# Score shift in two query chunks, and score pieces handed out in thirds between the other image's maxima

## What was changed

`shift` is issued per query chunk: chunk 0 once its 16 maxima blocks are read, chunk 1 when all are. `PIECES` is reordered so that the four pieces of chunk 0 come first. The scores' PE generator yields after each head pair's weights and after the values, so three turns per piece. The tile `pt` alternates by piece, `pv` has one copy per image, and each chunk of it is saved as soon as its pieces are done. One string replaces three, so that scores of image 1 (z) begin in the turns in which its last maxima (y) are taken.

```diff
-MEMORY_TURN = "omm" + "ppppqppq" + "xxxxq" * 4 + "x" * 6 + "d"
-SCORE_TURN = "u" + "x" * 6 + "s" + "sxx" * 18 + "ssst"
-SCORE_TURN2 = "sa" + "ssa" * 3 + "ssr" * 2 + "sr" * 8 + "sssw"
+ATTENTION_TURN = ("omm" + "ppppqppq" + "xxxxq" * 4 + "xxd" + "x" * 8 + "u" + "x" * 15 +
+                  "sysyu" + "syysysy" * 7 + "t" + "syysysy" + "sysysy" + "sysysys" + "zyzt" +
+                  "zz" + "za" + "zzzza" * 2 + "zza" + "zzzzr" * 2 + "zzr" * 5 + "rrrw")
-PIECES = [(kb, q0, q1) for kb in range(NT)
-          for q0, q1 in (((kb * TP, 448), (448, TOK)) if kb < 4 else ((kb * TP, TOK),))]
+PIECES = [(kb, kb * TP, 448) for kb in range(4)] + [(kb, max(448, kb * TP), TOK) for kb in range(NT)]
+EARLY_PIECES = 4
+EARLY_FILLS = 4 * NH
-        pv = sb("pv", [128, TOK])
+        pv = each("pv", [128, TOK])
-        SHIFT_BANK = [6, 4]
+        SHIFT_BANK = 6
...
             def residual():
-                pool.wait_ge(S["smax_read"], 1)
+                pool.wait_ge(SP[1]["qkl_ready"], 2)
...
             def shift(i):
-                pe.wait_ge(S["max_ready"], i + 1)
-                if not i:
-                    pe.wait_ge(S["rest_saved"], 2 * OWN)
                 for c, (t0, t1) in enumerate(CHUNKS):
+                    if c == 0:
+                        pe.wait_ge(S["smax_read"], FILLS * i + EARLY_FILLS)
+                    else:
+                        pe.wait_ge(S["max_ready"], i + 1)
+                    if i:
+                        pe.wait_ge(S["pv_saved"], c + 1)
+                    else:
+                        pe.wait_ge(S["rest_saved"], 2 * OWN)
                     for t in range(t0, t1):
...
                     last.then_inc(S["mxt_ps"], 1)
-                yield
+                    yield
             def scores(i):
-                if i:
-                    pe.wait_ge(S["exp_done"], 22)
-                def weights(n):
+                def weights(n, hp):
                     kb, q0, q1 = PIECES[n]
...
+                    m = 22 * i + 2 * n + hp
+                    if n == 0:
+                        pe.wait_ge(S["mrow_act"], 4 * i + 2 * hp + 2)
+                    if n == EARLY_PIECES:
+                        pe.wait_ge(S["mrow_dve"], 4 * i + 2 * hp + 2)
+
+                    if m >= 2:
+                        pe.wait_ge(S["exp_done"], m - 1)
+                    else:
+                        pe.wait_ge(S["smax_read"], FILLS)
...
-                weights(0)
-                yield
-                if i:
-                    pe.wait_ge(S["pv_saved"], 2)
-                for n in range(1, len(PIECES) + 1):
+                for n in range(len(PIECES) + 1):
                     if n < len(PIECES):
-                        weights(n)
-                    yield
-                    values(n - 1)
-                    yield
+                        for hp in range(2):
+                            weights(n, hp)
+                            yield
+                    if n:
+                        values(n - 1)
+                        yield
...
(ScalarE)
             def scores(i):
+                def saved(c, pieces):
+                    act.wait_ge(S["pv_ps"], 11 * i + pieces)
+                    copy(pv[i][:, tok_cols(c)], P[:, 6 + c, 0:width(c)]).then_inc(S["pv_saved"], 1)
                 for n, (kb, q0, q1) in enumerate(PIECES):
...
+                    if 11 * i + n >= 2:
+                        act.wait_ge(S["pv_ps"], 11 * i + n - 1)
+                    for hp in range(2):
...
+                        nc.scalar.activation(pt[0:TP, (11 * i + n) % 2, 2 * hp:2 * hp + 2, q0:q1],
...
+                        yield
+                    if n == EARLY_PIECES + 1:
+                        saved(0, EARLY_PIECES)
                     if n:
                         yield
-                act.wait_ge(S["pv_ps"], 11 * i + 11)
-                if i:
-                    act.wait_ge(S["yn_ready"], 2 * i)
-                for c in range(2):
-                    copy(pv[:, tok_cols(c)], P[:, 6 + c, 0:width(c)]).then_inc(S["pv_saved"], 1)
+                saved(1, len(PIECES))
```

More of the change, by code:

```diff
@@ L280, in vit_block @@
         qk = [silu_1[0:QK, :], silu_2[0:QK, :]]
-        qk_sin = [yn[0:QK, :], pv[0:QK, :]]
+        qk_sin = [yn[0:QK, :], pv[1][0:QK, :]]
         early_room.close()
@@ L322, in second_pass @@
         def second_pass(recall, memory, prepare, residual, maxima, shift, scores, after, route, spread, experts, finish):
-            in_turn(MEMORY_TURN, o=recall(), m=memory(), p=prepare(0), q=prepare(1), d=residual(), x=maxima(0))
-            in_turn(SCORE_TURN, u=shift(0), s=scores(0), x=maxima(1), t=shift(1))
-            in_turn(SCORE_TURN2, s=scores(1), a=after(0), r=route(0), w=spread(0))
+            in_turn(ATTENTION_TURN, o=recall(), m=memory(), p=prepare(0), q=prepare(1), d=residual(), x=maxima(0), u=shift(0),
+                    s=scores(0), y=maxima(1), t=shift(1), z=scores(1), a=after(0), r=route(0), w=spread(0))
             in_turn(EXPERT_TURN, e=experts(0), a=after(1), r=route(1), v=spread(1))
@@ L622, in scores @@
                             pool.wait_ge(S["exp_done"], i * 22 + 2 * n + hp + 1)
-                            d = pt[0:TP, kb % 2, 2 * hp:2 * hp + 2, kb * TP:(kb + 1) * TP]
+                            d = pt[0:TP, (11 * i + n) % 2, 2 * hp:2 * hp + 2, kb * TP:(kb + 1) * TP]
                             nc.gpsimd.affine_select(out=d, in_=d, compare_op=ALU.is_ge, fill=0.0, base=0,
@@ L944, in prepare @@
                 yield
-                yield
+                if not i:
+                    yield
                 yield
@@ L1007, in shift @@
                     for t in range(t0, t1):
-                        last = mm(P[64:96, SHIFT_BANK[i] + c, (t - t0) * TP:(t - t0 + 1) * TP], mx[i][:, t, :],
+                        last = mm(P[64:96, SHIFT_BANK + c, (t - t0) * TP:(t - t0 + 1) * TP], mx[i][:, t, :],
                                   ident[0:TP, 0:TP], start=True, stop=True)
                     last.then_inc(S["mxt_ps"], 1)
-                yield
+                    yield
             def scores(i):
-                if i:
-                    pe.wait_ge(S["exp_done"], 22)
@@ L1018, in weights @@
-                def weights(n):
+                def weights(n, hp):
                     kb, q0, q1 = PIECES[n]
[L1021 to L1034, removed]
+                    m = 22 * i + 2 * n + hp
[5 more added lines that the diff above has]
+                        pe.wait_ge(S["exp_done"], m - 1)
+                    else:
+                        pe.wait_ge(S["smax_read"], FILLS)
+                    for j in range(2):
+                        first_q = min(q0, q1 - LEAST)
+                        last = mm(P[0:TP, (m % 2) * 2 + j, 0:q1 - first_q], kx[i][:, hp, kb * TP:(kb + 1) * TP],
+                                  qx[i][:, 2 * hp + j, first_q:q1], start=True, stop=True)
+                    last.then_inc(S["st_ps"], 1)
@@ L1042, in values @@
                         pe.wait_ge(S["diag_done"], 14 * i + 2 * kb + 2)
-                    c = q0 >= 448
+                    c = n >= EARLY_PIECES
                     for h in range(NH):
                         last = mm(P[32 * h:32 * h + 32, 6 + c, q0 - 448 * c:q1 - 448 * c], v1[i][:, kb, h // 2, :],
-                                  pt[0:TP, kb % 2, h, q0:q1], start=(kb == 0), stop=(kb == (6 if c else 3)))
+                                  pt[0:TP, (11 * i + n) % 2, h, q0:q1], start=(kb == 0), stop=(kb == (6 if c else 3)))
                     last.then_inc(S["pv_ps"], 1)
-                weights(0)
-                yield
-                if i:
-                    pe.wait_ge(S["pv_saved"], 2)
-                for n in range(1, len(PIECES) + 1):
-                    if n < len(PIECES):
-                        weights(n)
-                    yield
-                    values(n - 1)
-                    yield
+                for n in range(len(PIECES) + 1):
+                    if n < len(PIECES):
+                        for hp in range(2):
+                            weights(n, hp)
+                            yield
+                    if n:
+                        values(n - 1)
+                        yield
             def after(i):
@@ L1065, in after @@
                 if not i:
-                    pe.wait_ge(S["mrow_act"], 4 * OWN)
-                    pe.wait_ge(S["mrow_dve"], 4 * OWN)
+                    pe.wait_ge(S["smax_read"], FILLS * OWN)
                 pe.wait_ge(S["pv_saved"], 2 * i + 2)
                 for c in range(2):
-                    mm(P[:, DEN_BANK[i] + c, 0:width(c)], con[:, C_DEN:C_DEN + 128], pv[:, tok_cols(c)], start=True,
+                    mm(P[:, DEN_BANK[i] + c, 0:width(c)], con[:, C_DEN:C_DEN + 128], pv[i][:, tok_cols(c)], start=True,
                        stop=True).then_inc(S["den_ps"], 1)
@@ L1378, in shift @@
                 for h in range(NH):
-                    nc.scalar.activation(qx[i][64:96, h, tok_cols(0)], P[64:96, SHIFT_BANK[i], 0:width(0)], ACT.Copy,
```

(35 more changed lines are left out.)

## What the kernel has to compute

```python
scores = jnp.einsum('bhtd,bhsd->bhts', q, k) / jnp.sqrt(jnp.float32(HD))
causal = jnp.tril(jnp.ones((Tx, Tx), dtype=bool))
scores = jnp.where(causal[None, None], scores, jnp.float32(-1e+30))
att = jax.nn.softmax(scores, axis=-1)
y = jnp.einsum('bhts,bhsd->bhtd', att, v).transpose(0, 2, 1, 3).reshape(Bx, Tx, Cx)
x = x + y @ wo.T
```

## Where the time went without the edit

| what | value |
|---|---|
| median of 3 runs | 345.26 us (343.85 to 345.73) |
| the profiled execution, its own time | 344.99 us |
| its span on the slowest core (core 3) | 343.2 us |
| spans of the 8 cores | 338.6 to 343.2 us |
| PE busy | 290.8 us (85%) |
| DVE / ACT / POOL busy | 214.4 / 188.5 / 43.7 us |
| mean granted TensorE clock, core 3 | 0.924 |

### Its profile

The page is one execution under the profiler, slowest core; times in us unless marked ns, Lnnn a source line. Parts: engine busy times, 40 slices in busy tenths (PEclk is TensorE's granted clock), DMA queues, the critical chain, the costliest instruction groups (busy, mean ns, idle before and its releaser), DMA issues.

```text
span 343.2 us, 8978 instructions; the slowest of 8 cores (338.6 to 343.2 us)
## 1 busy us (share of the span) xinstructions
PE 290.8 (85%) x3772; PEld 178.0 (52%) x3772; DVE 214.4 (62%) x503; ACT 188.5 (55%) x361; POOL 43.7 (13%) x66
## 2 busy tenths in 40 slices
PE   2787679899999997787679789969887997999996
PEld 1242136666766666424566545545445655565563
DVE  1246837888888886546499637744556667645452
ACT  1399775777766772157345234558566473534441
POOL 8001200000000000060020001112320311211211
PEclk9999789999999999789658559999999998999999
DMA  6999100000000000000000000000000000010000
GB/s 150 285 268 184 27 0 7 4 4 4 4 4 4 5 5 4 0 2 0 0 1 0 2 0 1 2 0 0 3 1 2 1 2 0 0 25 0 0 14 13
DMA packets 4377, 8.81 MB, mean 26 GB/s; under 512 B 2512, under 2 KB 3152, under 8 KB 4208
## 3 DMA queue, kind: packets, MB, share of 16 engines
q1 hardware_dynamic: 4336, 8.23, 10.1%
HBM read 7.82 MB, written 0.40 MB: 24 GB/s over the span
## 4 chain that ended last, share of the span: by engine, by line
PE 61%; DVE 18%; ACT 8%; issue 7%; DMA 3%; POOL 1%; SPq 0%; DVEq 0%; ACTq 0%
PE P L1128 10%; PE P L776 7%; PE P L720 6%; PE P L763 4%; PE P L1153 4%; PE P L714 4%; PE P L1150 4%; PE P L993 3%; DMA x1f<-in_patches 3%; PE P L1045 3%; DVE dz_rows L1583 3%; PE P L1032 3%; DVE dsum L1546 2%; PE P L877 2%; DVE masked L1727 2%
## 5 line engine op out<-in xcount | busy, mean ns | idle before, releaser
L1452 ACT ACTIVATE su<-P 128x448 f32<-128x448 f32 (+3 forms) x48 | 23.8, 498 | 37.1 <-PE P L1128 34.8
L1128 PE MATMUL P<-xm,wmh 128*128 128x448 f32 (+3 forms) x96 | 36.1, 378 | 3.6 <-ACT su L1452 1.8
L1399 ACT ACTIVATE pt<-P 112x672 f32<-112x672 f32 (+3 forms) x44 | 26.1, 642 | 19.6 <-PE P L1032 19.2
L1844 DVE TENSOR_TENSOR hh<-su,P 128x448 f32<-128x448 f32 (+3 forms) x48 | 26.4, 561 | 11.7 <-ACT su L1452 10.1
L1128 PE MATMUL P<-xm,wml 128*128 128x448 f32 (+3 forms) x96 | 33.1, 347 | 0.0
L993 PE MATMUL P<-kx,qx 128*112 128x336 f32 (+4 forms) x80 | 28.4, 434 | 3.8 <-DVE mx L1727 2.3
L1727 DVE CUSTOM_DVE_ANT_0 masked<-P,con 112x336 f32<-112x336 f32 (+5 forms) x56 | 24.8, 469 | 7.1 <-PE P L993 6.9
L1206 ACT ACTIVATE si<-P,fraw 128x512 f32<-128x512 f32 (+1 forms) x26 | 17.4, 669 | 21.6 <-PE P L714 21.5
L776 PEld LDWEIGHTS P<-dz_rows,xs_rows 64*64 64x64 f32 x784 | 21.3, 133 | 10.4 <-DVE dz_rows L1583 10.4
L1128 PEld LDWEIGHTS P<-xm,wmh 128*128 128x128 f32 (+1 forms) x96 | 18.1, 188 | 16.3 <-issue 9.8
L776 PE MATMUL P<-dz_rows,xs_rows 64*64 64x128 f32 x784 | 24.4, 272 | 1.0 <-DVE dz_rows L1583 1.0
(11 more groups left out here) (232 smaller groups left out, 647.7 us busy)
## 6 DMA issues: line engine op xcount, KB each, us to landing
x1f<-in_patches SPq DMA_DIRECT2D x2, 768.0 KB, 12.5
mraw<-in_w SPq DMA_DIRECT2D x2, 724.0 KB, 19.8
con<-in_con SPq DMA_DIRECT2D x1, 991.0 KB, 16.5
x1f<-in_patches SPq DMA_DIRECT2D x1, 832.0 KB, 14.6
rope<-in_rope SPq DMA_DIRECT2D x1, 588.0 KB, 16.9
x1f<-in_patches SPq DMA_DIRECT2D x1, 512.0 KB, 10.2
own<-in_own SPq DMA_DIRECT2D x1, 392.0 KB, 10.7
w<-in_w SPq DMA_DIRECT2D x1, 384.0 KB, 20.8
```

Source lines behind the costliest of these rows:

```text
L1128: last = mm(P[0:m, b + n % 2, 0:width(c)], w[:, o:o + m], xm[j][:, tok_cols(c)], start=(w is wmh), stop=(w is wml))
L1399: nc.scalar.activation(pt[0:TP, kb % 2, 2 * hp:2 * hp + 2, q0:q1], P[0:TP, b:b + 2, unread:unread + q1 - q0], ACT.Exp, scale=float(HD) ** ...
L1452: nc.scalar.activation(su[0:r, n % 2, 0:w], P[0:r, 2 + n % 2, 0:w], ACT.Silu).then_inc(S["silu_done"], 1)
L1844: V.tensor_tensor(hh[0:r, g % 2, m % 3, 0:w], su[0:r, m % 2, 0:w], P[0:r, 4 + m % 2, 0:w], ALU.mult).then_inc(S["hh_ready"], 1)
```

## Measured

Faster: a run takes 3.0% less time than it did.

| what | before | after |
|---|---|---|
| median | 345.50 us (343.85 to 345.88, 4 runs) | 334.58 us (334.36 to 335.68, 4 runs) |
| ratio, 95% interval | | 0.9699 (0.9661 to 0.9738) |
| the profiled execution, its own time | 344.99 us | 334.54 us |
| its span, slowest core | 343.2 us (core 3) | 332.8 us (core 7) |
| PE / DVE / ACT / POOL busy | 290.8 / 214.4 / 188.5 / 43.7 us | 285.6 / 214.8 / 190.2 / 43.4 us |

10.9 us came off, 3.0%. The windows of the slowest core after, in the columns of the earlier trace rows: image 0's maxima; the two images interleaved, up to image 1's last maximum; image 1's scores with the first image's tail; the first 8 us of the experts.

A forecast was written before the change was run, and what follows sets the result against it. The prediction took TensorE and the handovers around the score shift as the bound; 3.9 us from the gap before the interleaved stage plus 3.3 us behind it made 7.2 us off 345.3, so 338.1 us, range 333.3 to 342.8.

The forecast's parts named there:

- The two handovers: Around the score shift, before and behind the interleaved stage of both images: 3.9 and 3.3 us to go, 7.2 us together.
- Chunk 0 of the shift runs while maxima are still being taken, and scores need only that chunk: Score shift: the first part of the shift overlaps the maxima and suffices for the first four score pieces.
- Gap one goes, but not its work: 6.90 us before the interleaved stage: six maxima blocks (1.8 us) and six shift matmuls (1.2 us) remain, so 3.9 us go.
- Of the second gap 3.3 us go: 4.70 us behind the interleaved stage: 14 shift matmuls stay on PE (1.4 us), the other 3.3 us go.
- Thirds ... I count nothing: Interleaved stage: maxima between the two head pairs should trim PE's waits for ScalarE; only 0.46 us idle, counted as nothing.
- The last stage stays as it is: Scores of image 1 with the first image's tail: 23.00 us, PE busy 20.50, left unchanged.
- The low clock at the dense stage: Interleaved stage at 0.65 instead of 0.89: 9.7 us more, giving 347.8 us; slower by over 0.5% had chance 0.10.

## Afterwards

### Why the prediction came out as it did

The time, 334.58 us, lies in the range given (333.3 to 342.8), and faster was right; the gain was forecast at 7.2 us and measured at 10.9. The two handovers, put at 7.2 us, were worth 6.2 by the runs; 4.3 us came from a hunk that the sum did not hold. That the time still lies in the range is owed to the range's width.

- **The main cause.** Two things carry the outcome. An image's first scores no longer wait for all its shift rows, nor stand behind six maxima blocks of the other image: with both put back in the changed kernel the time was 341.42 us, a ratio to the kernel before of 0.9879 against 0.9699, so they are worth 1.8 points, 6.2 us (1.8% of 345.5). Of that the wait for all rows is 4.7 us (339.82 us, 0.9834, with the shift issued after all blocks, its matmuls and the first scores waiting for all of it, and the six blocks left out) and the blocks 1.6 us. The rest is the value projection of image 1 on PE, one turn later: alone on the kernel before it gave 341.92 us, a ratio of 0.9876, 4.3 us.
- **The step that failed by omission: nothing ahead of the first maximum was in the sum.** In the kernel before PE stood 2.30 us on image 1's projection, which waits for DVE, then took 2.82 us for it, and image 0's row spreads stood behind it; DVE sat idle 3.86 us for them. The diff moves that projection, and the prediction did not cost it. It is 4.3 us of the 10.9 by the run with that move alone, 2.6 us by the run with it taken back.
- **"Chunk 0 of the shift runs while maxima are still being taken, and scores need only that chunk" held, but not because chunk 0 is issued early.** In the changed kernel its eight matmuls start 8.0 us before image 0's last maximum is done. With image 0's shift issued after all its blocks they still start 1.5 us before it, since they wait only for their own 16 blocks, and the kernel took 332.18 us, not more than 334.58. What matters is what the matmuls and the scores wait for. The gap's 6.79 us from last maximum to first score became 0 in the changed kernel, 1.5 us with the late issue, 4.06 us with the waits for all rows, 6.79 us with the blocks as well.
- **"Gap one goes, but not its work" held, but the work was under-sized.** The six blocks and the six shift matmuls were put at 3.0 us; the way from image 0's first score to image 1's last maximum grew by 5.3 us (25.6 to 30.9, core medians). On core 3 PE starts 189 matmuls there for 147 before: the six blocks, 14 shift matmuls instead of six, as chunk 0 of image 1 comes here too, and 22 of the scores and values that had stood behind that maximum.
- **"Of the second gap 3.3 us go" was not measured by itself.** From image 1's last maximum to its first score 4.79 us became none. With image 1's shift issued after all its blocks 1.50 us came back, the first image's denominators came 0.7 us later, and the one execution took 335.50 us; with the waits for all rows 2.77 us came back. So most of this gap, too, went without the early issue. How the 6.2 us split between the two gaps no run shows.
- **"Thirds ... I count nothing" fits what was measured.** With the waits and the blocks put back and the thirds left in, the ratio to the kernel before is 0.9879, that of the projection's move alone 0.9876.
- **"The last stage stays as it is" was near:** the way from the denominators to the last values fell from 22.2 to 20.6 us, since more score turns now stand ahead of the denominators; that only moves the border: from the first score to the last values it was 54.1 us before, second gap included, and 54.9 us after.
- **The low clock at the dense stage, the rival for a slower end, was there but short.** The first 4.5 us of it were granted 0.52 on core 7, as the gap before had been granted 0.50 on core 3; from there to its end the clock was 1.00. The stage as a whole had 0.93, not 0.65. The kernel with image 0's shift issued late had 1.00 in those 4.5 us, and the way from its first score to the denominators was 2.8 us shorter. About 1.4 us were lost elsewhere: the stretch from the first expert to the end went from 83.4 to 84.8 us in the core medians. It differs from core to core within one execution: before, two of eight cores took 84.8 us, after, five. The first 8 us of the experts on two cores of one execution of the changed kernel show where; the first line is a core that took 84.8 us from there to the end, the second one that took 83.5:

```profile
246.40:254.40 8.00, 7.37 (x27) 6.03 (x27) 3.77 (x7) 2.63 (x6) 0.00 (x0) 0.58 0.00 0
```

```profile
245.00:253.00 8.00, 7.32 (x38) 4.40 (x39) 5.75 (x11) 3.14 (x6) 1.42 (x1) 1.00 0.00 0
```

At 0.58 PE finished 27 matmuls in 8 us, at 1.00 38. What tipped one core and not the other was not tried.

What stays open: the change of Pool's wait (the last section) was not run alone; the two waits that are worth 4.7 us were not taken apart; and the 2.6 us that came back with the projection put back against the 4.3 us that it gave alone lie within each other's intervals.

### What to carry to other kernels

On an engine that works in order, look at what stands behind each waiting instruction, not only at what it waits for: one projection issued a turn early kept DVE idle for 3.86 us, and six blocks held up scores that were ready. Split a handover by what its first reader needs, and test whether the shorter wait or the earlier issue brings the gain: here it was the wait (4.7 us for both images), while the early issue moved the first image's denominators 0.7 us ahead for one image, and for the other the kernel was no slower without it. Cost every hunk of a diff, small ones ahead of the stage that the change is named for too.

### What the runs showed of the hardware

- DVE took longer beside Pool. With Pool's wait as before, its two products ran beside DVE's `qkl` differences (two instructions that each read two tensors in SBUF), and DVE's pair took 2.36 us; with Pool started behind them, 1.03 us. Pool's second product took 1.08 us beside DVE and 0.91 us by itself. Timeline, before (core 4), then after (core 7):

```profile
171.65 1.15 POOL L604 TENSOR_TENSOR xln<-xc,rs_ln 128x448 f32<-128x448 f32 x1 [22.92 <-DVE mx L1727]
172.06 2.36 DVE L1702 TENSOR_TENSOR qkl<-silu,qkh 96x448 fp32r<-96x448 f32 x2
```

```profile
169.57 1.03 DVE L1704 TENSOR_TENSOR qkl<-silu,qkh 96x448 fp32r<-96x448 f32 x2
170.75 1.15 POOL L603 TENSOR_TENSOR xln<-xc,rs_ln 128x448 f32<-128x448 f32 x1 [20.32 <-DVE qkl L1704]
```

  The kernel with the projection moved alone, which keeps Pool's old wait, shows the long pair as well, and the changed kernel with the projection put back the short one, so it goes with Pool's wait. Its size, 1.33 us, is that of the 1.3 us by which the way from first maximum to first score differs between the kernel before (26.4 us) and the changed kernel with the waits for all rows and the six blocks put back (25.1 us); no run changes Pool's wait alone. The Trainium skill, "SBUF — State Buffer", section "Who interferes with whom", says that a DVE instruction with two SBUF inputs contends with a GpSimd instruction that reads SBUF, that the lock is exclusive, and that the order of issue decides who blocks. The traces agree: each of Pool's products started first (171.65 and 172.97 us against 172.06 and 173.21), and DVE's instructions took 1.23 and 1.21 us instead of 0.62 and 0.50, while they lay beside Pool's for 0.74 and 0.84 us.
- The granted clock fell in the maxima and stayed low into the scores: with PE busy 16.78 of 18.66 us there it was 0.77 on average (core 7), fell to 0.50, the lower of its two levels (1.2 GHz), at about 185.0 us, then PE stood idle 1.34 us ahead of its first score, and the next 4.5 us had 0.52. On the eight cores of that execution the first 4.5 us of the scores had 0.50 to 0.62. With image 0's shift issued after all its blocks they had 1.00 (2.4 GHz) on seven cores and 0.79 on one, and the stage from the first score to the denominators was 2.8 us shorter in the core medians. The clock was low there too, for about as long, but some 5 us earlier (core 7), under the last maxima, and the maxima took no longer: 18.3 us from the first to the end of the last, against 18.7 (core medians). What moved the low stretch no run shows. Windows of core 7, that kernel, then the changed one:

```profile
180.10:187.00 6.90, 6.90 (x23) 4.49 (x24) 5.94 (x21) 0.66 (x2) 0.00 (x0) 0.51 0.00 0
```

```profile
185.00:191.80 6.80, 5.44 (x17) 3.85 (x18) 3.86 (x15) 1.83 (x2) 0.77 (x2) 0.50 0.00 0
```
